# A selective-scan kernel: Softplus as one ScalarE function, its four blocks in one stretch, all side jobs placed anew

### What does this kernel compute?

```
dt = softplus(einsum('bsr,er->bse', dt, dtp_w) + dtp_b)
A = -exp(A_log)                              # 512 channels x 16 states
dA = exp(dt[..., None] * A)
dBu = dt[..., None] * Bm[:, :, None, :] * xi[..., None]
h = da * h + dbu;  y = einsum('bes,bs->be', h, c)      # over time
y = (y + xi * Dp) * silu(z);  out = einsum('bse,de->bsd', y, op_w)
```

### Which lines change?

Softplus becomes one ScalarE function on each of the four blocks, in one job `soft`, which has a function table of its own; it stands right ahead of the next step's `rstd` (two more table loads). It gives plus softplus, so the rate is negated once at the start, and the matrix that GpSimd builds `diagB` from loses its minus sign. VectorE's three operations go. Two of the four `dt` blocks get a second buffer. All jobs of all engines have new places (the tables of the first steps, the last step and the banks are left out here), and the loop over the blocks is written out.

```diff
-           23: [("ms.1", 2)], 24: [("dxT1", 1)], 26: [("xi0", 2), ("yt1", 0)], 28: [("xi1", 2), ("yt2", 0)],
-           30: [("xi2", 2), ("dxT2", 1)]}
-MAIN_ACT_FIRST = {3: [("yev3", -1)], 11: [("yev0", 0)], 19: [("yev1", 0)], 27: [("yev2", 0)]}
-MAIN_ACT = {1: [("xi3", 1)], 3: [("z0", 1)], 5: [("z1", 1)], 6: [("dt3", 0), ("silu_x", 1), ("z2", 1), ("silu_z", 0)],
-            8: [("ln3", 0)], 11: [("xp", 1)], 13: [("bT", 1)], 14: [("dt0", 1), ("skip3", 0)], 16: [("ln0", 1)],
-            17: [("dxT3", 0)], 18: [("dt1", 1)], 19: [("skip0", 1)], 20: [("ln1", 1)], 21: [("z3", 1), ("dxT0", 1), ("sq", 2)],
-            22: [("dt2", 1)], 23: [("skip1", 1)], 24: [("rstd", 2), ("ln2", 1)], 25: [("dxT1", 1)], 26: [("xi0", 2)],
-            27: [("skip2", 1)], 29: [("xi1", 2)], 31: [("xi2", 2), ("dxT2", 1)]}
-MAIN_DVE = {1: [("tap12", 1), ("tap20", 1)], 3: [("tap21", 1), ("tap22", 1)], 5: [("tap30", 1), ("tap31", 1), ("tap32", 1)],
-            7: [("q3", 0)], 9: [("gate3", -1), ("less3", 0)], 11: [("ndt3", 0)], 13: [("gate0", 0)],
-            15: [("res0", -1), ("q0", 1)], 17: [("less0", 1), ("ndt0", 1)], 19: [("res1", -1), ("q1", 1)],
-            21: [("less1", 1), ("ndt1", 1)], 23: [("q2", 1)], 25: [("less2", 1), ("norm0", 2), ("ndt2", 1), ("norm1", 2)],
-            27: [("tap00", 2), ("gate1", 0)], 29: [("gate2", 0), ("tap01", 2), ("tap02", 2)],
-            31: [("tap10", 2), ("tap11", 2)]}
...
+MAIN_PE = {0: [("dxT2", 0), ("z0", 1)], 3: [("z1", 1)], 4: [("z3.0", 1), ("z2", 1)], 6: [("z3.1", 1), ("yt2", -1)],
+           8: [("yt3", -1), ("xp.0", 1), ("xp.1", 1)], 9: [("dxT3", 0), ("xp.2", 1)],
+           10: [("xp.3", 1), ("out0.0", -1)], 11: [("out0.1", -1), ("bT", 1)],
+           12: [("out0.2", -1), ("out0.3", -1), ("dt0", 1)], 14: [("dt1", 1), ("dt2", 1)], 16: [("dt3", 1)],
+           17: [("ms.0", 2), ("ms.1", 2), ("yt0", 0)], 18: [("out1.0", -1), ("out1.1", -1)], 19: [("out1.2", -1)],
+           20: [("out1.3", -1), ("xi0", 2)], 22: [("xi1", 2), ("dxT0", 1)], 24: [("yt1", 0)], 27: [("xi2", 2)],
+           28: [("dxT1", 1)], 30: [("xi3", 2)]}
+MAIN_ACT_FIRST = {2: [("yev3", -1)], 10: [("yev0", 0)], 18: [("yev1", 0)], 25: [("yev2", 0)]}
+MAIN_ACT = {0: [("skip2", 0)], 2: [("z1", 1)], 3: [("skip3", 0)], 5: [("z2", 1)],
+            6: [("silu_x", 1), ("z3", 1), ("silu_z", 0)], 8: [("dxT3", 0)], 9: [("xp", 1)], 10: [("bT", 1)],
+            13: [("sq", 2)], 15: [("soft", 1), ("rstd", 2)], 18: [("skip0", 1)], 23: [("xi0", 2)], 24: [("dxT0", 1)],
+            25: [("skip1", 1), ("xi1", 2)], 27: [("xi2", 2)], 28: [("dxT1", 1)], 30: [("xi3", 2)],
+            31: [("dxT2", 1), ("z0", 2)]}
+MAIN_DVE = {1: [("tap22", 1), ("tap30", 1)], 3: [("tap31", 1), ("tap32", 1)], 7: [("gate2", -1)], 9: [("gate3", -1)],
+            13: [("res0", -1)], 19: [("norm0", 2), ("norm1", 2)], 21: [("res1", -1), ("gate0", 0)],
+            23: [("tap00", 2)], 25: [("tap01", 2), ("tap02", 2)], 27: [("gate1", 0), ("tap10", 2)],
+            29: [("tap11", 2), ("tap12", 2)], 31: [("tap20", 2), ("tap21", 2)]}
...
         hs = view(SLOTS_H, T)
         dA = view(RING, T)
-        dt = view(KI, T)
+        dt = view(2 + 2 * 2, T)
         dtxT = view(KI, NB, 128)
...
+
+        def dt_of(m, c):
+
+            return dt[:, c if c < 2 else c + 2 * (m % 2), :]
 
...
-            with eng.Fori(0, BLOCKS - 1) as bk:
+            for bk in range(BLOCKS - 1):
                 block_of(Phase(MAIN_STEPS, SLOTS, PRE_STEPS, bk), Phase(MAIN_STEPS, SLOTS, PRE_STEPS, bk, 1))
             block_of(Phase(MAIN_STEPS, SLOTS, PRE_STEPS, BLOCKS - 1), None)
...
-                    for k in (2, 3) if ph.main() else (1, 2, 3):
+                    for k in range(KI):
                         await_read_of(act, ph, m, f"z{k}")
...
-                elif name[:2] == "dt":
-                    act.wait_ge(maxed.sem, maxed.at(ph, m, c))
-                    await_done(act, ph, m, name)
-                    nc.scalar.activation(u, job_bank(ph, name), ACT.Abs).then_inc(soft.sem, 1)
-                    act.wait_ge(soft.sem, soft.at(ph, m, 4 * c + 1))
-                    nc.scalar.activation(u, u, ACT.Exp, scale=-1.0).then_inc(soft.sem, 1)
-                    act.wait_ge(lessened.sem, lessened.at(ph, m, c - 1))
-                    act.wait_ge(soft.sem, soft.at(ph, m, 4 * c + 2))
-                    nc.scalar.activation(seen[:, c % 2, :], u, ACT.Identity, bias=1.0).then_inc(soft.sem, 1)
-                elif name[:2] == "ln":
-
-                    act.wait_ge(soft.sem, soft.at(ph, m, 4 * c + 3))
-                    act.wait_ge(maxed.sem, maxed.at(ph, m, c + 1))
-                    nc.scalar.activation(job_bank(ph, f"dt{c}"), seen[:, c % 2, :], ACT.Ln).then_inc(soft.sem, 1)
+                elif name == "soft":
+
+                    nc.scalar.preload_act_table_set(SOFTPLUS)
+                    act.wait_ge(decay.sem, decay.at(ph, m - 1, 2 * DS))
+                    act.wait_ge(dtx_ready.sem, dtx_ready.at(ph, m))
+                    for k in range(KI):
+                        await_done(act, ph, m, f"dt{k}")
+                        nc.scalar.activation(dt_of(m, k), job_bank(ph, f"dt{k}"), ACT.Softplus
+                                             ).then_inc(read_of(ph, f"dt{k}"), 1)
+                    if not (ph.main() and ph.has(m, 1)):
+                        nc.scalar.preload_act_table_set(LOG_EXP)
...
             act.wait_ge(cst_loaded, 64)
             nc.scalar.activation(rate[:, :, :], rate[:, :, :], ACT.Exp).then_inc(cst_exp, 1)
+            act.wait_ge(cst_exp, 1)
+            nc.scalar.activation(rate[:, :, :], rate[:, :, :], ACT.Copy, scale=-1.0).then_inc(cst_exp, 1)
             act.wait_ge(cst_ready, 1)
...
-                elif name[0] == "q":
-
-                    dve.wait_ge(soft.sem, soft.at(ph, m, 4 * c + 2))
-                    dve.wait_ge(decay.sem, decay.at(ph, m - 1, (c + 1) * DS))
-                    nc.vector.scalar_tensor_tensor(dt[:, c, :], job_bank(ph, f"dt{c}"), 0.0, u, ALU.max, ALU.add
-                                                   ).then_inc(maxed.sem, 1)
-                elif name[:4] == "less":
-                    o = job_bank(ph, f"dt{c}")
-                    dve.wait_ge(soft.sem, soft.at(ph, m, 4 * c + 4))
-                    nc.vector.scalar_tensor_tensor(o, seen[:, c % 2, :], -1.0, o, ALU.add, ALU.subtract
-                                                   ).then_inc(lessened.sem, 1)
-                elif name[:3] == "ndt":
-
-                    dve.wait_ge(maxed.sem, maxed.at(ph, m, c + 1))
-                    dve.wait_ge(lessened.sem, lessened.at(ph, m, c + 1))
-                    nc.vector.scalar_tensor_tensor(dt[:, c, :], job_bank(ph, f"dt{c}"), 0.0, dt[:, c, :],
-                                                   ALU.max, ALU.subtract).then_inc(read_of(ph, f"dt{c}"), 1)
```

More of the change, by code:

```diff
@@ L40 @@
 SILU = "silu_and_others"
[L43 to L48, removed]
+SOFTPLUS = "softplus"
@@ new lines @@
+PRE_BANK = {"out0": 1, "out1": 2, "yt3": 0, "dxT1": 0, "ms": 1, "dxT2": 0, "xi0": 1, "xi1": 2, "dxT3": 0, "xi2": 1,
+            "xi3": 2, "z0": 0, "z1": 0, "z2": 0, "z3": 0, "yt0": 1, "xp": 2, "yt1": 1, "bT": 0, "dt0": 2, "dt1": 0,
+            "dt2": 1, "dt3": 2, "yt2": 1, "dxT0": 0}
+MAIN_BANK = {"z0": 1, "z1": 2, "z2": 2, "z3": 0, "yt2": 1, "dxT3": 2, "yt3": 1, "xp": 0, "out0": 1, "bT": 2,
+             "dt0": 0, "dt1": 2, "dt2": 1, "dt3": 0, "ms": 2, "yt0": 1, "out1": 0, "xi0": 2, "xi1": 0, "dxT0": 1,
+             "yt1": 1, "xi2": 2, "dxT1": 1, "xi3": 0, "dxT2": 1}
@@ L49 @@
 PARTS = {"ms": KD, "xi": KD, "z": KD, "xp": KI, "out": KI}
 PRE_PE = {0: [("out0.0", -1), ("out0.1", -1)], 1: [("out0.2", -1)], 2: [("out1.0", -1), ("out1.1", -1)],
[5 rows of a table removed]
-PRE_ACT_FIRST = {2: [("yev3", -1)], 10: [("yev0", 0)], 18: [("yev1", 0)], 26: [("yev2", 0)]}
-PRE_ACT = {0: [("ln3", 0)], 2: [("skip1", 0)], 5: [("sq", 1)], 6: [("dxT1", 0)], 7: [("rstd", 1), ("skip2", 0)],
[4 rows of a table removed]
-PRE_DVE = {1: [("less3", 0), ("ndt3", 0)], 3: [("gate3", -1)], 5: [("res0", -1), ("res1", -1)],
[5 rows of a table removed]
-PRE_POOL = {6: [("dtx2", 0)], 10: [("dtx3", 0)], 28: [("dtx0", 1)], 31: [("dtx1", 1)]}
@@ L73 @@
-MAIN_PE = {0: [("xi3", 1)], 2: [("z0", 1)], 4: [("z1", 1)], 5: [("dt3", 0)], 6: [("z2", 1)], 7: [("yt3", -1)],
[6 rows of a table removed]
-MAIN_ACT_FIRST = {3: [("yev3", -1)], 11: [("yev0", 0)], 19: [("yev1", 0)], 27: [("yev2", 0)]}
-MAIN_ACT = {1: [("xi3", 1)], 3: [("z0", 1)], 5: [("z1", 1)], 6: [("dt3", 0), ("silu_x", 1), ("z2", 1), ("silu_z", 0)],
[4 rows of a table removed]
-MAIN_DVE = {1: [("tap12", 1), ("tap20", 1)], 3: [("tap21", 1), ("tap22", 1)], 5: [("tap30", 1), ("tap31", 1), ("tap32", 1)],
[5 rows of a table removed]
-LAST_BANK = {"fq0": 1, "fm0": 1, "fv0": 1, "fq1": 2, "fm1": 2, "fv1": 2, "fq2": 0, "fm2": 2, "fv2": 2}
@@ L93 @@
[L93 to L97, removed]
[6 rows of a table added]
+PRE_ACT_FIRST = {2: [("yev3", -1)], 9: [("yev0", 0)], 18: [("yev1", 0)], 25: [("yev2", 0)]}
@@ new lines @@
```

(36 more changed lines are left out.)

### What does the profiler show before the change?

One profiled execution on the slowest core, in us unless ns is written; L12 is line 12 of the kernel. 1 busy time (PEld: TensorE's weight loads), 2 busy tenths in 40 slices (PEclk: granted clock), 3 DMA queues, 4 the chain that ended last, 5 costly groups with the idle time before them and its releaser, 6 DMA issues. The chain is left out here.

```text
span 9071.8 us, 183384 instructions
## 1 busy us (share of the span) xinstructions
PE 7627.8 (84%) x67360; PEld 5132.1 (57%) x67360; DVE 7458.0 (82%) x7782; ACT 5989.7 (66%) x9297; POOL 6245.7 (69%) x3268
## 2 busy tenths in 40 slices
PE   7888788888888888888888888888889888888889
PEld 4666455555553555555553555555554565555554
DVE  5888699999984699999984699999984799999973
ACT  5776577777763677777763677777754677777753
POOL 4888577778771478787861587777761677777761
PEclk9999899999999999999999999999999999999999
DMA  1111111111110111111100111111100111111100
GB/s 60 49 49 44 53 49 42 45 41 45 46 39 24 53 45 42 45 41 52 53 31 19 53 45 41 45 50 54 41 31 23 48 45 46 52 48 45 41 31 14
DMA packets 133317, 390.18 MB, mean 43 GB/s; under 512 B 49580, under 2 KB 78188, under 8 KB 95552
## 3 DMA queue, kind: packets, MB, share of 16 engines
q1 hardware_dynamic: 132416, 378.25, 11.8%
HBM read 364.97 MB, written 13.24 MB: 42 GB/s over the span
## 5 line engine op out<-in xcount | busy, mean ns | idle before, releaser
L1411 POOL TENSOR_TENSOR arena<-arena 128x1024 f32<-128x1024 f32 x2304 | 5428.4, 2362 | 1506.3 <-DVE arena L1145 1468.1
L1145 DVE TENSOR_TENSOR_SCAN arena<-arena,ps 128x512 f32<-128x512 f32 x4608 | 5490.6, 1254 | 592.4 <-PE ps L513 368.6
L829 ACT ACTIVATE arena<-arena,rate 128x512 f32<-128x512 f32 (+1 forms) x4608 | 3116.1, 714 | 948.2 <-DVE arena L1145 938.4
L530 PEld LDWEIGHTS ps<-csts,arena 128*128 128x128 f32 x18432 | 2130.3, 143 | 618.1 <-issue 492.5
L530 PE MATMUL ps<-csts,arena 128*128 128x128 f32 x18432 | 2385.6, 277 | 29.4 <-POOL arena L1411 29.2
L513 PE MATMUL ps<-arena 32*128 32x128 f32 x36864 | 1392.5, 289 | 857.6 <-DVE arena L1145 840.3
L513 PEld LDWEIGHTS ps<-arena 32*128 32x128 f32 x36864 | 1168.8, 191 | 1122.7 <-DVE arena L1145 960.1
L566 PE MATMUL ps<-arena 128*128 128x512 f32 x1152 | 686.3, 727 | 232.0 <-DVE arena L1155 158.0
L1432 POOL TENSOR_TENSOR arena<-arena 128x512 f32<-128x512 f32 x288 | 370.9, 1288 | 591.9 <-DVE arena L1190 563.7
L571 PE MATMUL ps<-arena 128*128 128x512 f32 x1152 | 593.2, 629 | 6.1 <-ACT arena L923 3.4
L606 PE MATMUL ps<-arena 128*128 128x512 f32 x1152 | 556.3, 606 | 0.2
(11 more groups left out here) (109 smaller groups left out, 7580.3 us busy)
## 6 DMA issues: line engine op xcount, KB each, us to landing
arena<-c_rows SPq DMA_DIRECT2D x288, 1024.0 KB, 4.7
arena<-ip_x SPq DMA_DIRECT2D x20, 512.0 KB, 3.6
arena<-ip_z SPq DMA_DIRECT2D x20, 512.0 KB, 4.0
arena<-op_w SPq DMA_DIRECT2D x20, 512.0 KB, 3.8
hT<-xT SPq DMA_DIRECT2D x16, 512.0 KB, 3.8
arena<-w SPq DMA_DIRECT2D x8, 1024.0 KB, 5.2
out<-arena SPq DMA_DIRECT2D x64, 128.0 KB, 1.7
arena<-xp_w SPq DMA_DIRECT2D x20, 160.0 KB, 2.4
```

What stands on the lines that cost most here:

```text
L530: i = nc.tensor.matmul(acc[:, b * P:(b + 1) * P], hs[:, place(n, v) + s, b * P:(b + 1) * P], eye, start=False, stop=(v + 1) % CU == 0 and ...
L829: nc.scalar.activation(o, i, ACT.Exp, scale=rate[:, ph.layer(n), g:g + 1]).then_inc(decay.sem, 1)
L1145: nc.vector.tensor_tensor_scan(hs[:, place(n, v) + g % 2, :], dA[:, g % RING, :], quad[:, g % Q::Q], init[:, n % 2, g:g + 1] if ph.main() ...
L1411: nc.gpsimd.tensor_tensor(hs[:, a:a + 2, :], hs[:, a:a + 2, :], Crep[:, 2 * pair:2 * pair + 2, :], ALU.mult).then_inc(prod.sem, 1)
```

### How long did it take before?

| | before |
|---|---|
| time, median of 3 (lowest to highest) | 9079.29 us (9065.85 to 9079.42) |
| span of the profiled execution, first to last instruction | 9071.8 us |
| busy: TensorE, VectorE, ScalarE, GpSimd | 84%, 82%, 66%, 69% |
| main steps, 1200 to 2500 us (inside the loop): TensorE, VectorE, ScalarE, GpSimd busy | 1086.69, 1189.64, 944.41, 1033.12 us |
| VectorE instructions in those 1300 us | 1179 |
| the same from 7300 to 8600 us (the last block, which stands outside the loop) | 1181 |
| mean granted clock of TensorE, whole span | 0.955 |
| VectorE's three Softplus operations, 288 each | 194.2, 196.2, 197.1 us |
| ScalarE's four, 288 each | 170.1, 181.7, 181.5, 169.5 us |
| ScalarE's table loads: 4 places, 72 each | 92.4 us each |

### What did the forecast say?

The VectorE-TensorE turn-around was taken as the floor, 98.7 us a step; 7.1 less about 1.7 is 5.4 us, times 64 steps 345 us, plus perhaps 15; 9079 less 360 is about 8720. Predicted 8725 us, range 8630 to 8890.

### Faster or slower?

New time over old: 0.974, so faster.

| | before | after |
|---|---|---|
| time, median (lowest to highest) | 9076.34 us (9065.85 to 9079.42, 4 runs) | 8835.89 us (8833.34 to 8860.42, 4 runs) |
| ratio after : before, with 95% interval | | 0.974 (0.9729 to 0.9752) |
| span of the profiled execution | 9071.8 us | 8858.6 us |
| up to the first scan of the main steps | 1025.1 us | 1014.3 us |
| four blocks, first scan to last scan, sum | 6766.0 us | 6532.7 us |

The change made the kernel 240 us faster by the medians. The two profiled executions differ by 213.2 us, as the one of after is the slowest of its four. Of these, the blocks give 233.3 us and the first steps 10.8 us, the attention between the blocks takes 28.1 us back, and the part behind the last scan 2.8 us.

The account below looks back on a forecast made before the run.

Parts of the forecast that it names:

- VectorE and TensorE take turns: Main steps: input banks refill only after a group's four scans; this turn-around, 6.17 us, is the floor, 98.7 us a step.
- No gap holds more than two operations: Main steps, VectorE: with at most two operations a gap, a step of 105.8 us can come near 98.7 us.
- a late refill: Two main-step groups, 8.80 and 8.74 us: softplus part, norm products and root in a row delay the refill, 5.2 us excess.
- The step's remaining excess: Main steps: 1.5 to 2 us a step lost to late matmuls around ScalarE's new stretch; about 1.7 taken off 7.1 us.
- The stretch on ScalarE: Main steps: three table loads and six activations, 7.3 us without new decays, mostly fits under eight decays, some 10 us.
- the way to a slower kernel: ScalarE's stretch waits for matmuls beyond the eight decays; each step loses 3 us more than gained, 9270 us; slower 0.08.
- The first steps: The eight first steps, ahead of the main steps: perhaps 15 us more gain.
- Attention and the written-out loop: Attention and the loop over blocks: no gain, since the last block, written out before, ran at the same rate.

### Why was the prediction right in size and short in its reasons?

A group here is four scans; the gap behind it, in which VectorE does its other work, is named by its unit number.

The main cause of the gain is the new places of the jobs, above all of those around the norm. Before, VectorE made the norm in a gap of four operations (unit 25), TensorE stood 2.70 us for it and then ran the next input projection, `xi0`, at half clock (3.74 us for four matmuls that take 1.88 us at full clock), and the groups of gaps 25 and 27 took 8.37 and 8.59 us. After, the norm has a gap to itself (unit 19), ScalarE's root for it is done 4.7 us ahead (1485.00 against 1489.73 us) and TensorE is at work on the output projection meanwhile. The group that holds the norm takes 6.23 us, and those of gaps 25 and 27 take 6.54 and 6.35 us: 4.1 us a step less, of 3.8 us net. That VectorE has 8.2 us a step less to do is not the cause. With twelve operations of 0.67 us a step put back on VectorE in the new places, its busy time went from 6927.6 to 7349.4 us (before: 7458.0 us), and the kernel kept its time: 8846.15 us, 0.9753 of before. With every job in its old place and Softplus lightened on both engines (one `Abs` on ScalarE in its stead, nothing on VectorE, so that `dt` has other values) it took 9001.98 us, 0.993 of before.

Point by point:

- *VectorE and TensorE take turns, and a gap with up to two operations costs the same as an empty one.* Right. Groups with an empty gap, one or two operations take 6.15 to 6.36 us before and after, unless TensorE is late; with two operations put into each of four empty gaps of the kernel after, their groups stayed within 0.02 us or got shorter; and VectorE's idle time before its scans grew from 592.4 to 1001.7 us while its work shrank by 530 us.
- *No gap holds more than two operations, so the long groups vanish.* Here a step failed: that the long groups come from what stands in the gap, so that shorter gaps alone remove both. In the old places with only the norm's two products left in the gap, the first fell from 8.37 to 6.98 us and the second rose from 8.59 to 9.08 us. With the norm's products merely moved to the front of the gap the kernel took 9051.27 us, 20 us less than its own runs of before: the norm was ready 0.9 us before `xi0` began, but TensorE also needs a PSUM bank in which another job's result (`dxT1`) stands, and ScalarE had not read that yet. The second group is long since TensorE comes to it late and then is slow in it: `xi0` takes 1.9 us more than at full clock, of the 2.4 us that the group takes above 6.17, the length of a group that nothing holds up. The prediction had called it a late refill and had seen neither the bank nor the clock. The change moved `xi0` away from both, which the prediction had not given as a reason: that both groups vanished all the same is in part luck.
- *The step's remaining excess, about 1.7 us.* Mis-sized: the step takes 102.0 us, 3.3 us above 98.7 (sixteen groups of 6.17). The term left out was in the main the clock. In the group of gap 17, in which the new stretch on ScalarE ends, TensorE is busy from end to end, and has the same 59 matmuls in 7.80 us at a granted clock of 0.78 and in 6.20 us at 1.00: the group takes 7.77 us in the 33 steps in which the clock falls, 6.21 us in the other 27. That is 0.9 us a step; the groups of gaps 9 and 11, crowded with projections, give 0.7 us more than before; and the last four groups of the step, with the clock low in 17 to 56 of their 60, stand 1.0 us in all above 6.17 us each. The prediction counted 345 us for the main steps; the blocks gave 233 us.
- *The stretch on ScalarE fits under the eight decays.* Right. It was put at 7.3 us and took 10.7 us in one step shown (1474.18 to 1484.91, with waits for the last `dt` and for the mean square) and 9.1 us in the next, and still the scans waited 4.5 us in all for a decay. So the way to a slower kernel that the prediction named did not come about.
- *The first steps give about 15 us.* 10.8 us between the two profiled executions. In five executions of kernels with the new tables these steps took 999.8 to 1014.9 us, in four with the old ones 1018.9 to 1033.2 us; the means are 16 us apart.
- *Attention and the written-out loop give nothing.* Half wrong. From a block's last scan to the next one's first the kernel takes about 339 us where it took about 330 us, 28.1 us more in three times. In each of the three TensorE waits 4.1 us instead of 1.1 to 1.2 us for the next block's norm, and it is busy 17 us more in all: it has four matmuls of an input projection more to do ahead of the first scan (32 against 28), and the clock is low for 61.5 us in place of 41.9 us. No run took this apart. With only the loop written out, the kernel before took 9058.13 us, 0.9987 (0.9978 to 0.9997) of its time, some 13 us less.

The time came out 111 us above the forecast and inside the range, which was wide enough for the two misses of the same sign, the steps (112 us less than forecast) and the attention (28 us lost).

The Trainium skill, page "TensorE: Matmul & The Clock Gate", Part 1, says that the array runs at 1.2 or 2.4 GHz according to how busy TensorE has been lately, and at nothing between. The traces agree: the clock's record has only the two levels, full and half. In the five kernels with the norm in its old place TensorE stands twice in a row there, 2.3 us for the scans and then mostly 1.4 to 2.9 us for the norm or the bank, and the clock is low in the group behind in 52 to 57 of 60 steps. In the kernel after with a long gap put back it stands once, for 1.82 us, and the clock is low behind it in 18 of 60. That the standstills are what lowers the clock is what this pattern suggests; no run isolated it. The wait just ahead does not decide it alone: ahead of the group of gap 17 TensorE stood 1.25 us, whether the clock then fell or not, and in four kernels with the same jobs there it fell in 12, 23, 33 and 39 of 60 steps.

Still open: how much of the gain needs the one-function Softplus. Its old form ties VectorE's gap to ScalarE's `Ln` (the gap of unit 25 waited 1.48 us for it), and the new places with the old form were not tried. Nor was any of the new places tried by itself in the kernel before so that it reached its aim: that those around the norm weigh most is read from the lengths of the groups, and from the 91 us that a long gap at the norm cost when it was put back into the kernel after.

### What carries over to other kernels?

Where two engines take turns over a buffer, work that fits into the turn-around is free, and taking it out gains little. First ask of each long turn who stands still in it, for which of its conditions, and what that engine could do meanwhile: the new places with VectorE's work put back were worth 223 us here, and taking 8 us a step off the busiest engine of the main steps in the old places 69 us. A wait often has two conditions, here the norm and a PSUM bank, and meeting one only shows the other. Compare a group's matmuls at both clocks before blaming their number, and only in steps that have the same jobs; and, when testing with added work, check its mean duration in the profile against that of the work it stands for.

### What did the runs show of the hardware?

- A VectorE operation on 128x512 that read two SBUF operands took 1.9 us in the mean (2.51 us for one beside a GpSimd product), where one with an operand in PSUM took 0.68 us and a reduction of one SBUF operand 0.67 us. Two timelines of that run, of GpSimd and of VectorE:
```profile
1483.58 4.67 POOL L1399 TENSOR_TENSOR arena<-arena 128x1024 f32<-128x1024 f32 x2 [3.06 <-DVE arena L1144]
```
```profile
1486.28 2.51 DVE L1178 SCALAR_TENSOR_TENSOR arena<-csts 128x512 f32<-128x512 f32 x1
```
The VectorE operation starts while GpSimd's second product runs and ends half a microsecond behind it (1488.79 against 1488.25). All 720 of them started while a GpSimd product ran, and ended 0.54 to 0.55 us behind its end. The Trainium skill, page "SBUF — State Buffer", section "SBUF: two separate sides", calls the pair of ports that VectorE and GpSimd share an exclusive lock: of a VectorE operation with two SBUF inputs and a GpSimd operation that reads SBUF, the one that starts first has it for the whole instruction, and the other waits. The trace agrees.
- A switch of ScalarE's table took 1.28 us (`L956`, 1283 ns), and the function behind it started at once: at 1475.47 us for a load that began at 1474.18 us, and 0.01 us behind the load's end in all 72.
- The kernel after goes step by step in two rhythms. From the group of gap 17 to the same one of the next step the median is 102.4 us where the clock was low in that group (33 steps) and 100.9 us where it was not (27).
